# Plain staged weight loads with VectorE casts instead of casting DMAs, and the last normalised tiles transposed on TensorE, in an attention plus ternary feed-forward kernel on eight cores

### Which function is being tuned?

```python
# B, T, D, H, HD = 4, 4096, 1024, 16, 64
def attn(x):                        # x: layernorm of the input
    kc = conv1d(x, Wconv, width=3, stride=3)
    k_tmp = concat([x[:, :1], kc], axis=1)          # 1366 keys
    q, k, v = x @ Wq.T, k_tmp @ Wk.T, k_tmp @ Wv.T  # 16 heads of 64
    scores = q @ k.T * HD ** -0.5 + (3 * k_idx >= q_idx + 0.001) * -1e9
    return softmax(scores) @ v @ Wo.T + bo
def ffn(x):                         # x: layernorm again; hidden size 4096
    h = silu((x @ w1.T) * s1) * ((x @ w2.T) * s2)
    h = gelu((h @ h1.T) * g1)
    h = gelu((h @ h2.T) * g2)
    return (h @ w3.T) * s3
x = x + layernorm(attn(layernorm(x)))
x = x + layernorm(ffn(layernorm(x)))
```

### What does the change do?

The casting DMAs are gone: all 28 pieces of the attention weights and the first six of the feed-forward weights are now loaded as f32 by SyncE's queue, into `stage` buffers (seven in place of two, the new ones in memory that is free at that time), and cast by VectorE. The first weights stand in one list with the token tiles, `FIRST_LOADS`, which gives the order of the loads on SyncE and, with the layernorms, of the work on VectorE. The split of the bias `bo` into two bf16 parts moves to the start. The residual tiles of the first half have eight places and not three, so that none is reloaded over another. Of the eight normalised tiles the last four are transposed by TensorE and copied by ScalarE (`transpose_x2` in the tensor program, `x2_evac`); the first four stay with the DMA. The order and the PSUM banks of the last projections by Wo change with it.

```diff
-    early = [("w", i) for i in range(4)] + [("t", i) for i in range(9)]
-    q0, q1 = q(0), q(1)
-    t_at, w_at = {3: 1, 5: 1, 7: 1, 8: 1, 9: 1, 11: 1, 12: 1, 13: 1, 15: 1}, [6, 8, 10, 11, 12, 13, 14, 15]
-    i, w = 9, 4
-    for n, it in enumerate(q0):
+    early = [("t", i) for i in range(9)]
+    t_after, i = [3, 5, 7, 8, 9, 11, 12, 13, 15], 9
+    for n, it in enumerate(q(0)):
         early.append(it)
-        for _ in range(t_at.get(n, 0)):
+        if n in t_after:
             early.append(("t", i))
             i += 1
-        if n in w_at:
-            early.append(("w", w))
-            w += 1
-    for n, it in enumerate(q1):
-        early.append(it)
-        if w < NA:
-            early.append(("w", w))
-            w += 1
-    early += [("cp", 0, 0), ("cp", 0, 1)]
+    early += q(1) + [("cp", 0, 0), ("cp", 0, 1)]
...
-    x2 = conv(3, 0, 8) + [(0.0, ("bo",))] + qs(3) + qs(2) + k(2) + v(2) + [(0.0, ("ring", 0))]
+    cast = lambda p: [(0.0, ("cast", p))]
+    q3, q2 = qs(3), qs(2)
+    x2 = conv(3, 0, 8) + [(0.0, ("bo",))] + q3[:8] + cast(24) + q3[8:] + cast(25) + q2[:6] + cast(26) + q2[6:12]
+    x2 += cast(27) + q2[12:] + [(0.0, ("xr", 0))] + k(2) + [(0.0, ("xr", 1))] + v(2)
     kv = k(3) + v(3)
-    x2 += kv[:4] + [(3.5, ("wo", 0))] + kv[4:8] + [(3.5, ("wo", 1))] + kv[8:] + [(0.0, ("ring", 1))]
-    late += _spread(x2, s(32, 62)) + [("wo", 2)] + s(62, 64) + [("wo", 3)] + s(64, 68) + [("ring", 2)]
-    for r in range(4):
-        at, banks = late.index(("wo", r)), 0
-        for n in range(at + 1, len(late)):
-            banks += 2 if late[n][0] == "wo" else late[n][0] in "qkvtc"
-            if banks >= 2:
-                break
-        late.insert(min(n, late.index(("s", 65))) if r == 3 else n, ("wn", r))
-    late += [("wo", 4), ("wo", 5), ("wn", 4), ("wo", 6), ("wn", 5)]
+    x2 += kv[:4] + [(3.5, ("wo", 0))] + kv[4:8] + [(0.0, ("ldf", 0)), (3.5, ("wo", 1))] + kv[8:]
+    x2 = _spread(x2, s(32, 63))
+    for r in range(2):
+        n, banks = x2.index(("wo", r)) + 1, 0
+        while x2[n - 1][0] != "s" and banks + (x2[n][0] in "qkvtc") < 2:
+            banks += x2[n][0] in "qkvtc"
+            n += 1
+        x2.insert(n, ("wn", r))
+    late += x2 + [("ldf", 1)] + s(63, 65) + [("wo", 2), ("wn", 2), ("wo", 3), ("cast", 28), ("cast", 29)] + s(65, 67)
+    late += [("wn", 3), ("cast", 30), ("cast", 31)] + s(67, 68) + [("ld",)]
+    late += [("wo", 4), ("wn", 4), ("wo", 5), ("wn", 5), ("wo", 6), ("cast", 32), ("cast", 33)]
...
+FIRST_LOADS = [(s[0], int(s[1:])) for s in
+               ("x0 x1 w0 x2 x3 w1 x4 x5 w2 x6 x7 w3 x8 x9 x10 x11 x12 w4 x13 x14 w5 x15 x16 w6 x17 w7 w8 w9 w10 "
+                "w11 w12 w13 w14 w15 w16 w17 w18 w19 x18 w20 x19 w21 x20 w22 w23").split()]
 NF = 176
 NR = 6
 B0 = 2
 MASK_PE = 30
 LAG = 2
 WO_AT = 136
-LOADS = []
-for _n in range(NR, 2 * NF):
+LOADS = [("a", n) for n in range(NA + 4)]
+for _n in range(2 * NF):
     LOADS.append(("f", _n))
     if WO_AT <= _n < WO_AT + 4:
         LOADS.append(("o", _n - WO_AT))
 POS = {what: i for i, what in enumerate(LOADS)}
+STAGE_OF = [i % 2 for i in range(NA)] + [4] * 4 + [2, 3, 4, 5, 6, 2] + \
+    [i % 2 for i in range(len(LOADS) - NA - 4 - NR)]
+LAST_USE = {}
+PREV, USE = [], []
+for _i, _k in enumerate(STAGE_OF):
+    PREV.append(LAST_USE.get(_k, -1))
+    USE.append(USE[PREV[-1]] + 1 if PREV[-1] >= 0 else 0)
+    LAST_USE[_k] = _i
...
+        stage = [at(f"stage{i}", o, 2048, F32) for i, o in enumerate(
+            (STAGE, STAGE + 8192, 49152, 57344, 0, 65536, 73728))]
...
-        xres = [[at(f"xresa{i}", 16384 + 4096 * i, D, F32) for i in range(3)],
+        xres = [[at(f"xresa{i}", o, D, F32) for i, o in enumerate(
+                     (81920, 86016, 90112, 94208, 116736, 120832, 124928, 45056))],
                 [at(f"xresb{i}", TOP + 16384 + 4096 * i, D, F32) for i in range(2)]]
-        x2ln = [[at(f"x2a{i}", o, D, BF16) for i, o in enumerate((28672, 30720, 12288))],
+        x2ln = [[at(f"x2a{i}", 28672 + 2048 * i, D, BF16) for i in range(8)],
                 [at("x2b", TOP + 24576, D, BF16)]]
-        bo2 = [at("bo2a", 14336, D, BF16), at("bo2b", HOLE, D, BF16)]
-        bo_f = xres[0][2]
+        bo2 = [at("bo2a", 10240, D, BF16), at("bo2b", HOLE, D, BF16)]
+        bo_f, bo_s = at("bo_f", 116736, D, F32), at("bo_s", 120832, D, BF16)
...
                 for p in range(loads[0], upto):
                     kind, i = LOADS[p]
-                    if p >= 2:
-                        sy.wait_ge(s_cast, p - 1)
-                    src = fw[i % NF] if kind == "f" else aw[NA + i]
-                    sy.dma_start(stage[p % 2][:, :], src).then_inc(s_stage[p % 2], 16)
+                    if PREV[p] >= 0:
+                        sy.wait_ge(s_cast, PREV[p] + 1)
+                    src = fw[i % NF] if kind == "f" else aw[i] if kind == "a" else aw[NA + i]
+                    sy.dma_start(stage[STAGE_OF[p]][:, :], src).then_inc(s_stage[STAGE_OF[p]], 16)
                 loads[0] = max(loads[0], upto)
             def load_x(t):
@@ -417,9 +430,15 @@
             load_x(0)
             sy.dma_start(cst_sb[:, :], cst).then_inc(s_cst, 16)
+            load_x(1)
             sy.dma_start(scales[:, :], sc_in).then_inc(s_scl, 16)
-            for t in range(1, 21):
-                load_x(t)
+            load_weights(1)
+            sy.dma_start(bo_f[0:64, :], bo_r[0:64, :]).then_inc(s_bo, 16)
+            for kind, i in FIRST_LOADS:
+                if kind == "x" and i >= 2:
+                    load_x(i)
+                elif kind == "w":
+                    load_weights(i + 1)
...
-                    sy.wait_ge(s_xps[ch][r % n], 16 * (r // n))
+                    sy.wait_ge(s_xps[ch], 16 * (r - n + 1))
                     sy.wait_ge(s_x2n, G - n + 1)
-                elif (ch, r) == (0, 2):
-                    sy.wait_ge(s_bod, 1)
...
                 elif it[0] == "bo":
                     sy.wait_ge(s_pg, conv_end[3])
-                    sy.dma_start(bo_f[:, :], bo_r).then_inc(s_bo, 16)
+                    load_weights(NA + 1)
+                    sy.wait_ge(s_bos, 16)
+                    sy.dma_start(bo2[0][0:64, :], bo_d).then_inc(s_bo, 16)
                     for r in range(2):
                         load_wo(0, r)
+                elif it[0] == "xr":
+                    if it[1] == 0:
+                        sy.wait_ge(s_pg, max(conv_end[3], q_end[2], q_end[3]))
+                    for r in range(4 * it[1], 4 * it[1] + 4):
                         load_xres(0, r)
+                elif it[0] == "cast" and it[1] < NA + 3:
+                    load_weights(it[1] + 2)
+                elif it[0] == "ldf":
+                    if it[1] == 0:
+                        sy.wait_ge(s_pg, k3_end)
+                        load_weights(POS[("f", 3)])
+                    else:
+                        sy.wait_ge(s_pg, v_end[3])
+                        load_weights(POS[("f", 5)])
                 elif it[0] == "wn":
                     r = it[1]
                     if r + 2 < 4:
                         load_wo(0, r + 2)
-                    load_xres(0, r + 2)
-                    if r in (1, 2, 3, 5):
+                    if r in (1, 2, 3):
                         transpose_x2(r - 1)
                     if r == 3:
                         transpose_x2(3)
-                elif it[0] == "ring" and it[1] == 2:
+                elif it[0] == "ld":
                     sy.wait_ge(s_pva, 64)
-                    load_weights(2)
+                    load_weights(POS[("f", NR)] + 2)
...
+            g.wait_ge(s_bod, 1)
+            g.dma_start(bo_d, bo_s[0:64, :]).then_inc(s_bos, 16)
             for it, b, e in zip(FIRST, before, stored):
-                if it[0] == "w":
-                    i = it[1]
-                    g.dma_start(cut(first_w[i // 4], i % 4, 2048), aw[i]).then_inc(s_w[i], 16)
-                elif it[0] == "ring":
-                    u = it[1]
-                    if u == 0:
-                        g.wait_ge(s_pg, max(q_end[3], conv_end[3], v_end[2]))
-                    elif u == 1:
-                        g.wait_ge(s_pg, v_end[3])
-                    else:
-                        g.wait_ge(s_pva, 64)
-                    for n in (2 * u, 2 * u + 1):
-                        g.dma_start(cut(ring[u], n % 2, 2048), fw[n]).then_inc(s_ring[n], 16)
-                elif it[0] == "bo":
-                    g.wait_ge(s_pg, conv_end[3])
-                    for i in range(4):
-                        g.dma_start(cut(woT[0], i, 2048), aw[NA + i]).then_inc(s_wol, 16)
-                elif it == ("wo", 0):
-                    g.wait_ge(s_bod, 1)
-                    g.dma_start(bo_d, bo2[0][0:64, :]).then_inc(s_bos, 16)
-                elif it[0] == "q":
+                if it[0] == "q":
...
+                if kind == "a" and i < NA:
+                    dst = cut((wq, wcv[0], wcv[1], wcv[2], wk, wv)[i // 4], i % 4, 2048)
+                elif kind == "a":
```

(191 more changed lines are left out.)

10 lines of the change are left out of this document (2 added, 8 removed).

### What does the profiler show before the change?

One profiled execution on the slowest core, in us unless ns is written; L12 is line 12 of the kernel. 1 busy time (PEld: TensorE's weight loads), 2 busy tenths in 40 slices (PEclk: granted clock), 3 DMA queues, 4 the chain that ended last, 5 costly groups with the idle time before them and its releaser, 6 DMA issues.

```text
span 3195.3 us, 42076 instructions; the slowest of 8 cores (3176.0 to 3195.3 us)
## 1 busy us (share of the span) xinstructions
PE 3045.5 (95%) x15702; PEld 1422.0 (45%) x15702; DVE 1101.9 (34%) x1681; ACT 1083.2 (34%) x1617; POOL 187.6 (6%) x270
## 2 busy tenths in 40 slices
PE   4799786999999999999999999999999999999997
PEld 3445542444444444444444444444444444444443
DVE  5035454555444444444433324432111111111123
ACT  4145453666555555555523301311110101011002
POOL 1222330000000000000000000300000000000002
PEclk9779897999999999999999999999999999999998
DMA  7845787555666566556575563844443444334452
GB/s 195 144 104 108 153 168 185 160 171 166 181 170 178 159 179 181 169 171 166 169 236 194 180 185 126 281 150 158 158 152 142 155 158 158 145 146 158 158 201 96
DMA packets 304264, 528.30 MB, mean 165 GB/s; under 512 B 231072, under 2 KB 232224, under 8 KB 259264
## 3 DMA queue, kind: packets, MB, share of 16 engines
q1 hardware_dynamic: 286544, 473.03, 48.0%
q0 software_dynamic: 17520, 52.58, 6.9%
HBM read 456.72 MB, written 32.11 MB: 153 GB/s over the span
## 4 chain that ended last, share of the span: by engine, by line
PE 90%; DMA 3%; DVE 3%; issue 2%; ACT 1%; SPq 0%; DVEq 0%; POOLq 0%; ACTq 0%; POOL 0%
PE pf L1393 56%; PE pf L1372 13%; PE pf L1416 7%; PE po_b L1323 2%; PE ps_b L1303 2%; PE pr L1232 2%; DMA q_d<-ev 2%; PE pr L1267 1%; PE pf L1185 1%; PE pg L1223 1%; PE pr L1276 1%; DMA lx<-x_kv 1%; PE pr L1251 1%; PE pr L1185 1%; DVE att L738 0%
## 5 line engine op out<-in xcount | busy, mean ns | idle before, releaser
L1393 PE MATMUL pf<-hsl,ring 128*128 128x512 bf16 x4096 | 895.3, 379 | 0.0
L1393 PE MATMUL pf<-csl,ring 128*128 128x512 bf16 x4096 | 892.0, 379 | 0.0
L685 DVE CAST ring<-stage 128x2048 bf16<-128x2048 f32 x346 | 419.4, 1232 | 949.8 <-PE pf L1393 815.9
L1393 PEld LDWEIGHTS pf<-hsl,ring 128*128 128x128 bf16 x4096 | 395.6, 98 | 490.3 <-issue 22.1
L1393 PEld LDWEIGHTS pf<-csl,ring 128*128 128x128 bf16 x4096 | 397.0, 98 | 487.0 <-issue 14.1
L1372 PE MATMUL pf<-x2T,ring 128*128 128x512 bf16 x2048 | 451.2, 381 | 13.1 <-DVE hsl L832 8.3
L1372 PEld LDWEIGHTS pf<-x2T,ring 128*128 128x128 bf16 x2048 | 200.1, 98 | 251.3 <-issue 19.8
L1059 ACT ACTIVATE hsl<-pf,scales 128x512 bf16<-128x512 f32 x128 | 87.9, 687 | 464.3 <-PE pf L1393 463.7
L1059 ACT ACT_TABLE_LOAD x116 | 148.8, 1283 | 277.2 <-PE pf L1393 277.1
L1032 ACT ACT_TABLE_LOAD x128 | 164.2, 1283 | 175.1 <-DVE att L764 175.1
L1416 PE MATMUL pf<-ring,hsl 128*128 128x512 bf16 x1024 | 221.3, 379 | 0.0
(11 more groups left out here) (140 smaller groups left out, 1783.5 us busy)
## 6 DMA issues: line engine op xcount, KB each, us to landing
stage<-fw SPq DMA_DIRECT2D x346, 1024.0 KB, 6.1
lx<-x_kv SPq DMA_DIRECT2D x33, 512.0 KB, 4.8
wcv<-aw POOLq DMA_DIRECT2D x12, 512.0 KB, 21.4
xresa<-x_own SPq DMA_DIRECT2D x8, 512.0 KB, 5.4
xp_d<-xresa POOLq DMA_DIRECT2D x8, 512.0 KB, 4.7
stage<-aw SPq DMA_DIRECT2D x4, 1024.0 KB, 6.2
xresb<-x_own SPq DMA_DIRECT2D x8, 512.0 KB, 8.3
xp_d<-xresb POOLq DMA_DIRECT2D x8, 512.0 KB, 4.6
```

The source lines that it names most:

```text
L685: v.tensor_copy(dst, stage[p % 2][:, :]).then_inc(s_cast, 1)
L1393: ins = t.matmul(pf[2 * (m % 2) + th][:, :], cut(wt, k, 128), src[:, k * 1024 + th * 512:k * 1024 + th * 512 + 512], start=(k == 0), stop= ...
```

### How fast was the old version?

| | |
|---|---|
| time, median of 3 runs | 3187.83 us (3185.31 to 3189.85) |
| profiled execution: time, span of its slowest core | 3196.85 us, 3195.3 us |
| spans of the eight cores | 3176.0 to 3195.3 us |
| TensorE (PE) busy | 3045.5 us, 95% of the span |
| VectorE (DVE), ScalarE (ACT) busy | 1101.9 us, 1083.2 us |
| chain that ended last | PE 90%, DMA 3%, DVE 3%, issue 2%, ACT 1% |
| staged load, 1024 KB, issue to landing (median) | 6.1 us |
| cast of a staged piece on VectorE, 128x2048 f32 to bf16 | 1232 ns |
| first query projection on TensorE starts at | 46.74 us |
| last matmul of the first convolution chunk ends at | 160.8 us |
| longest waits of PE, by what it waited for | ptr <- DVE lb 37.2 us in 11; ps_c <- ACT pc 25.7 us in 9; pg <- ACT ev 18.2 us in 12 |

### Faster or slower?

New time over old: 1.0098, so slower.

The changed kernel takes 3219.9 us (median), 31 us more than before; the ratio is 1.0098, with a 95% interval of 1.0078 to 1.0118. The forecast was 3165 us, faster. In some executions, whatever the kernel, one half of the chip runs at a lower clock for a large part of the time; all comparisons here leave those out.

A forecast was written before the change was run, and what follows sets the result against it. TensorE is busy for 95% of the span, so only its idle time in two places can be won: 20 us in the first projections plus 3 us into the feed-forward. 3187.8 - 23 = 3165 us, 8 in 10 between 3145 and 3183 us.

The forecast's parts named there:

- The step that failed: First projections: VectorE's 24 casts of 1.23 us fall where it is idle, with no busy time from 82 to 162 us.
- The strongest way to the other side: SyncE's queue becomes the bottleneck, convolution weights come no sooner, Wo loads delay attention transposes: about 3200 us; slower 0.09.
- The first stage: First projections, 47 to 162 us: casting loads leave GpSimd's queue, returning 20 of TensorE's 28.6 us idle.
- The passage into the feed-forward: Gaps before matmuls awaiting residual sums and gate: about 8 of 14.4 us back, less transposes and casts, some 3 us.

### Why was the prediction wrong?

**Main cause.** The changed kernel is 31 us slower because of one wait of about 65 us: ScalarE, in its program order, waits for VectorE's statistics of token tile 18 before it copies the transposed tile 17, for which TensorE waits. The change put the casts of 16 more weight pieces, each waiting for its load, in front of these statistics on VectorE, and the loads of 13 pieces in front of the tile's own load on SyncE. With only that look ahead capped in ScalarE's program the kernel took 3157.93 us, 62 us less than the change and 1.15% less than before; with only tile 18's load and statistics moved ahead of 16 of the pieces it took 3158.7 us. So the rest of the change gains about 31 us, the wait costs about 62 us, and nothing else has to be named for the sign of the result.

**The step that failed.** The prediction said that VectorE's 24 casts of 1.23 us fall where it is idle, since it had no busy time at all from 82 to 162 us, and so put their cost at nothing. The casts are cheap, and half of them did fall there: 12 instructions, 14.64 us of busy time from 82 to 128 us. But time on an idle engine is not free if a result that another engine needs stands behind the new work in the same stream. The cost is not the 1.23 us of a cast, it is the wait for its load: between 76 and 135 us the casts follow each other every 2.5 to 5.2 us, at the pace at which the pieces land. The prediction priced VectorE's added work by its busy time, and did not ask which of its instructions would now come later, nor who waits for them. The trace of before gave the order away and hardly its price: there ScalarE took tile 18's deviation in front of its copy of tile 17, and waited 0.41 us for the statistics (core 2); most of TensorE's 5.9 us in that place was a query store, for which ScalarE waited 3.78 us. The Trainium skill (TensorE: Matmul & The Clock Gate, section "Architectural detail: the array is 16× 32×32, not 1× 128×128", the paragraph on engine queue depths) says that ScalarE and VectorE take their instructions strictly first in, first out; the trace agrees, with ScalarE idle for 64.16 us in front of a 0.29 us instruction while copies behind it were ready.

**The strongest way to the other side.** The prediction named SyncE's queue as the likeliest way to a slower kernel: loads behind waits for casts, weights no sooner than before, about 3200 us. The direction came true, the mechanism only in part: SyncE's queue did hold a load behind waits for casts, but that of token tile 18 (issued at 111.04 us), and not weights for which TensorE stood. With the look ahead capped, the convolution waits 5.85 us for weights, once.

**The first stage, 20 us forecast.** The prediction expected 20 of the 28.6 us that TensorE idles between 47 and 162 us. Taken from the run with the look ahead capped, this term was right in size: on core 2 the stretch from the first query projection to the first key projection shrank from 108.06 us (46.69 to 154.75) to 88.64 us (42.11 to 130.75), which is 19.4 us (19.4 to 22.8 us on cores 0 to 5). Not all of it is idle time: on core 2 12.6 us is, and the other 6.8 us is TensorE's busy time for the same matmuls, 80.27 us at a granted clock of 0.89 before and 73.44 us at 0.94 then. The prediction did not reckon with the clock, so on this core the size is partly luck; on core 0, granted 0.97 before, the idle time alone fell by 20.9 us. Another 4.6 us came from the earlier start of the queries, which the prediction left out. The reason is the one it gave: ScalarE's waits for query stores. Waits of ScalarE on core 2, first before (40 to 160 us):

```profile
ACT ev L1002 <- DMA q_d<-ev: 48.8, 17, 3.8
```

then with the look ahead capped (40 to 140 us):

```profile
ACT ev L1028 <- DMA q_d<-ev: 10.0, 9, 2.6
```

**The passage into the feed-forward, 3 us forecast.** The prediction expected 8 of 14.4 us of gaps back (waits of TensorE for residual sums and for the gate), less 4.8 us for transposes and casts. The size is about right and the reasons only in part. From the first projection by Wo to the first scores of the second half, core 0 went from 124.8 to 124.0 us and core 2 from 125.8 to 119.1 us with the look ahead capped. On core 2 TensorE's waits for residual sums in this stretch did fall, from 16.6 us in four to 4.7 us in two, but the gate still waits 6.84 us (6.28 before), and a new gap of 11.0 us arose. It has a form like that of the main cause, work in ScalarE's order behind results of VectorE. This is the timeline of core 2 with the look ahead capped:

```profile
451.75 2.36 DVE L703 CAST ring<-stage 128x2048 bf16<-128x2048 f32 x2
...
457.48 2.36 DVE L703 CAST ring<-stage 128x2048 bf16<-128x2048 f32 x2
457.56 0.29 ACT L939 ACTIVATE wst<-wst,att 128x1 f32<-128x1 f32 x1 [4.44 <-DVE wst L831]
...
458.62 1.24 ACT L987 ACTIVATE x2a<-xresa,wst 128x1024 bf16<-128x1024 f32 x1
459.77 0.58 ACT L1042 ACTIVATE oTc<-po_a 128x512 bf16<-128x512 f32 x1
460.49 3.57 PE L1222 MATMUL pf<-woa,oTc 128*128 128x512 bf16 x8 [11.01 <-ACT oTc L1042]
```

ScalarE copies the last attention output (`oTc`), for which TensorE stands, only after the whole normalisation of the fourth tile, and that waits for VectorE, which casts two pieces of feed-forward weights in between (the casts at 451.75 us; those at 457.48 us come after the result). These two casts are busy for 2.36 us and wait for no load, so on this trace most of the 11 us is the order itself. What either is worth was not tried apart.

**What the prediction left out.** VectorE stood 19.6 to 21.4 us at the bias load in the middle of the attention before, and TensorE 20.1 to 21.9 us behind it. Moving the bias split alone gained 0.18% (about 5.7 us), since most of the gap (14.92 of 21.87 us on core 2) only passed to a transpose by DMA that ran beside the casting loads of Wo.

Without the one wait, the forecast of 3165 us would have been 7 us too high, and within its range.

### What carries over to other kernels?

When work moves to an idle engine, list the instructions that stand behind it in that engine's stream, and who waits for them; price the move by the waits of the new work (here its loads), not by its busy time. A loop that runs ahead "by two" at its last turn reaches into the next phase's data: harmless while that phase starts at once (a wait of 0.41 us, and nothing in the total that the runs resolve), 65 us when its producer gets a new queue of work. A long gap that one cause ends may have a second cause right behind it, so one part of a change that closes it alone can show a quarter of what the row promises.

### What did the runs show of the hardware?

A 1024 KB plain f32 load by SyncE landed in 6.8 us (median, through two buffers) with the DMA engines moving 287 GB/s (share 0.86), where a casting load of the same piece by GpSimd (counted as 512 KB) needed 21.4 us at 177 GB/s (share 1.04), with several of them under way at once; the 48 KB stores in GpSimd's queue landed in 3.3 us in place of 18.7. In the Trainium skill, the page DMA: Bandwidth & Descriptors (SWDGE vs HWDGE vs iDMA) states that a cast during a DMA is possible only from GpSimd; here every casting load stands in GpSimd's queue, and the change had to leave that path to leave that queue.

While TensorE stood idle its granted clock was 0.50, the 1.2 GHz level, from 82 to 128 us, and 0.78 from 128 to 162 us, in which work came back at 139.55 us. The 128 query matmuls after the gap of 65.5 us took 17.40 us, at a granted clock of 0.91. Where the look ahead was capped they followed a gap of 1.26 us and took 15.84 us, at 1.00; where tile 18 was moved they followed a gap of 2.54 us and took 17.34 us, at 0.91. So the clock cost these matmuls about 1.6 us after the long gap, and as much after a gap of 2.54 us.

The cores of one run differ by more than many a change: in the profile before, core 2 had a granted clock of 0.90 from 47 to 162 us and 1.00 from 162 to 200 us, core 6 0.81 in both, and core 6, the slowest, reached the first key projection 7.5 us later (162.30 against 154.75 us). Milestones are therefore compared core by core.
